# Edge loop of a graph layer: transposed masks made by ScalarE from a second layout of dst, another order of the work on VectorE, five gather slots

## The edit

A second layout of dst (`dstT`, with 4 x 128 edges of a block along the free axis) is made ahead of the launch and read in groups of four blocks, each row broadcast to 32 partitions. ScalarE makes the transposed mask of a block from it by two activations, |node - dst| and Relu(1 - that), where before TensorE transposed and ScalarE copied. TensorE's transposes go. VectorE's order becomes weigh(n), accumulate(n-1), logits(n+1), prepare(n+3), and `accumulate` takes the column register that `prepare` loaded. The gather slots go from four to five.

```diff
-    SL, ML = 4, 4
+    SL, ML = 5, 4
...
-    maskT = carve(2, P)
+    maskT = carve(ML, P)
...
+    dst_turned = carve(TURN_S, TURN_B, P, dt=I32)
...
+            def turned_load(i):
+                act.dma_start(dst_turned[:, i % TURN_S].rearrange("p b e -> p (b e)"), bcast(g["dstT"][i], 1, WIN)).then_inc(turned_in[i % TURN_S].sem, 16)
...
-            def mask_copy(n, s):
+            def distance(n):
+
+                if n % TURN_B == 0:
+                    turned_in[n // TURN_B % TURN_S].wait(act, 16 * (n // TURN_B // TURN_S + 1))
+                if n >= ML:
+                    act.wait_ge(dlog_ps, n - (ML - 1))
+                act.activation(maskT[:, n % ML, :], dst_turned[:, n // TURN_B % TURN_S, n % TURN_B, :], ACT.Abs, bias=node_of[:, n:n + 1]).then_inc(maskT_ps, 1)
+
+            def match(n):
 
                 act.wait_ge(maskT_ps, n + 1)
-                act.activation(maskT[:, s % 2, :], ps_s[s % 2][:, 0:P], ACT.Copy).then_inc(maskT_ready, 1)
+                act.activation(maskT[:, n % ML, :], maskT[:, n % ML, :], ACT.Relu, bias=ones[:, 0:1], scale=-1.0).then_inc(maskT_ready, 1)
...
             def body(n, s, ahead=2):
                 act.wait_ge(logits_ready, n + 1)
-                act.activation(ex_ps(s), lg[:, s % 2], ACT.Exp).then_inc(ex_ready, 1)
-                if ahead == 2 or n + 2 < BLOCKS:
-                    mask_copy(n + 2, s + 2)
+                act.activation(ex_ps(n), lg[:, n % 2], ACT.Exp).then_inc(ex_ready, 1)
+                if n + 2 < BLOCKS:
+                    match(n + 2)
+                if n + 3 < BLOCKS:
+                    distance(n + 3)
...
-            def turn(n, s):
-                pe.wait_ge(mask_ready, n + 1)
-                pe.transpose(ps_s[s % 2][:, 0:P], mask[:, n % ML].rearrange("p j w -> p (j w)"), ident[:, :]).then_inc(maskT_ps, 1)
-
             def node_logits(n, s):
                 pe.wait_ge(maskT_ready, n + 1)
+                pe.wait_ge(mask_ready, n + 1)
+                if n >= 2:
+                    pe.wait_ge(logits_ready, n - 1)
...
             def body(n, s, ahead=2):
                 if ahead == 2 or n + 1 < BLOCKS:
                     node_logits(n + 1, s + 1)
-                if ahead == 2 or n + 2 < BLOCKS:
-                    pe.wait_ge(logits_ready, n + 1)
-                    turn(n + 2, s + 2)
                 pe.wait_ge(w_ready, n + 1)
...
             def accumulate(n, s):
-                c = dve.value_load(column[0:1, at(n)], min_val=0, max_val=ACC_C - 2)
+                c = column_of.pop(n)
                 dve.wait_ge(block_ps, n + 1)
                 dve.wait_ge(block_done, n)
...
             def body(n, s, ahead=3):
-                logits(n, s)
-                if not isinstance(n, int) or n >= 1:
-                    accumulate(n - 1, (s + SL - 1) % SL)
                 weigh(n, s)
+                if n:
+                    accumulate(n - 1, (n - 1) % SL)
+                if n + 1 < BLOCKS:
+                    logits(n + 1, (n + 1) % SL)
                 if ahead == 3 or n + 3 < BLOCKS:
                     prepare(n + 3, s + 3)
```

More of the change, by code:

```diff
@@ L41 @@
 ACC_C = N_PAD // WIN + 1
-REGION = 15300
+TURN_B, TURN_S = 4, 2
+TURN_GROUPS = -(-BLOCKS // TURN_B)
+REGION = 17640
 WINDOWS = -(-N_NODES // WIN)
@@ L102, in at, with gps_layer @@
     return bass.ds(n * size, size)
-def gps_layer(nc, x, xT, src, dst, g_W, g_asrc, g_adst, g_bias, w_qkv, mem_kv, w_out, b_out, g_out, g_pre,
+def gps_layer(nc, x, xT, src, dst, dstT, g_W, g_asrc, g_adst, g_bias, w_qkv, mem_kv, w_out, b_out, g_out, g_pre,
               gamma, beta, Wr, br, W1, b1, W2, b2, out):
@@ L897, in main_stage @@
     bases = carve(BLOCKS, dt=I32)
+    node_of = bases.bitcast(F32)
     column = carve(BLOCKS + 1, dt=I32)
@@ L1053, in main_stage @@
         mix_out = [sem(f"mix_out{i}") for i in range(2)]
+        turned_in = [Since(x_in[1 + i], 16) for i in range(TURN_S)]
         ticks = g["ticks"]
@@ L1076, in main_stage, with ex_ps @@
         C_LAST = C0 + C_STEP * (X_GROUPS - 1)
-        def ex_ps(s):
-            return ps_p[s % 2][:, P:P + SUB * G_HEADS].rearrange("p (j h) -> p j h", h=G_HEADS)
+        def ex_ps(n):
+            return ps_p[n % 2][:, P:P + SUB * G_HEADS].rearrange("p (j h) -> p j h", h=G_HEADS)
         def carry_at(n, v):
@@ L1310, in _ @@
                 table_rows(n)
+            for i in range(TURN_S):
+                turned_load(i)
             act.memzero(xT_group[:, (X_GROUPS - 1) % XN].rearrange("p c n -> p (c n)")).then_inc(zeroed, 1)
@@ L1321, in _ @@
             act.memzero(acc[:, TAIL:LATE]).then_inc(zeroed, 1)
-            def mask_copy(n, s):
+            def distance(n):
[5 more added lines that the diff above has]
+            def match(n):
                 act.wait_ge(maskT_ps, n + 1)
-                act.activation(maskT[:, s % 2, :], ps_s[s % 2][:, 0:P], ACT.Copy).then_inc(maskT_ready, 1)
+                act.activation(maskT[:, n % ML, :], maskT[:, n % ML, :], ACT.Relu, bias=ones[:, 0:1], scale=-1.0).then_inc(maskT_ready, 1)
+                if n % TURN_B == TURN_B - 1 and n // TURN_B + TURN_S < TURN_GROUPS:
+                    turned_load(n // TURN_B + TURN_S)
             def body(n, s, ahead=2):
                 act.wait_ge(logits_ready, n + 1)
-                act.activation(ex_ps(s), lg[:, s % 2], ACT.Exp).then_inc(ex_ready, 1)
-                if ahead == 2 or n + 2 < BLOCKS:
-                    mask_copy(n + 2, s + 2)
+                act.activation(ex_ps(n), lg[:, n % 2], ACT.Exp).then_inc(ex_ready, 1)
[3 more added lines that the diff above has]
+                    distance(n + 3)
             def projections(n):
@@ L1383, in mixing @@
                     act.activation(s2[:, r], s1[:, r], ACT.Sqrt).then_inc(ss_sqrt, 1)
+            for n in range(3):
+                distance(n)
             for n in range(2):
-                mask_copy(n, n)
+                match(n)
             for n in range(FREE_FROM):
@@ L1424, in _ @@
             pe.wait_ge(bases_f_ready, 1)
+            pe.matmul(ps_s[1][:, 0:BLOCKS], ones[0:1, :], bases_f[0:1, 0, :], start=True, stop=True)
             pe.matmul(ps_s[0][:, 0:BLOCKS], ones[0:1, :], bases_f[0:1, 1, :], start=True, stop=True).then_inc(bases_ps, 1)
@@ L1432, in _ @@
                           start=True, stop=True).then_inc(drow_ps, 1)
-            def turn(n, s):
-                pe.wait_ge(mask_ready, n + 1)
-                pe.transpose(ps_s[s % 2][:, 0:P], mask[:, n % ML].rearrange("p j w -> p (j w)"), ident[:, :]).then_inc(maskT_ps, 1)
             def node_logits(n, s):
                 pe.wait_ge(maskT_ready, n + 1)
-                pe.matmul(ps_s[s % 2][:, 2 * P:2 * P + SUB * 8], maskT[:, s % 2, :],
+                pe.wait_ge(mask_ready, n + 1)
+                if n >= 2:
+                    pe.wait_ge(logits_ready, n - 1)
+                pe.matmul(ps_s[n % 2][:, 2 * P:2 * P + SUB * 8], maskT[:, n % ML, :],
                           dsel[:, n % ML].rearrange("p j c -> p (j c)"), start=True, stop=True).then_inc(dlog_ps, 1)
@@ L1453, in body @@
                     for h in range(G_HEADS):
-                        m = pe.matmul(ps_p[s % 2][h * WIN:(h + 1) * WIN, 0:HC], wts[:, s % 2, j, h, :],
+                        m = pe.matmul(ps_p[n % 2][h * WIN:(h + 1) * WIN, 0:HC], wts[:, n % 2, j, h, :],
                                       rows[:, s, j, h * HC:(h + 1) * HC], start=j == 0, stop=j == SUB - 1)
@@ L1527, in _ @@
             pe.wait_ge(here_ready, 1)
-            turn(0, 0)
-            turn(1, 1)
             node_logits(0, 0)
@@ L1674, in _ @@
             own.do(dve.tensor_scalar(here[:, 1, :], here[:, 0, :], -1.0, 1.0, ALU.mult, ALU.add))
+            own.do(dve.scalar_tensor_tensor(out=node_of, in0=here[:, 1, :], scalar=float(WIN), in1=ps_s[1][:, 0:BLOCKS], op0=ALU.mult, op1=ALU.add))
+            own.do(dve.scalar_tensor_tensor(out=node_of, in0=ps_s[0][:, 0:BLOCKS], scalar=-1.0, in1=node_of, op0=ALU.mult, op1=ALU.add))
+            own.do(dve.tensor_scalar(node_of, node_of, own_row[:, 0:1], -1.0, ALU.add, ALU.mult))
             dve.sem_inc(here_ready, 1)
@@ L1678, in _ @@
                 dve.wait_ge(table_out[i], 16 * XG * ((X_GROUPS + 1 - i) // 2))
+            column_of = {}
             def prepare(n, s):
-                c = dve.value_load(column[0:1, at(n)], min_val=0, max_val=ACC_C - 2)
+                c = column_of[n] = dve.value_load(column[0:1, at(n)], min_val=0, max_val=ACC_C - 2)
                 own.do(dve.tensor_scalar(t8[:, 0, :], drep[:, bass.ds(c, 1), :].squeeze(1), here[:, 0, at(n)], None, ALU.mult))
@@ L1692, in logits @@
                 dve.wait_ge(dlog_ps, n + 1)
-                d8 = ps_s[s % 2][:, 2 * P:2 * P + SUB * 8].rearrange("p (j c) -> p j c", c=8)
+                d8 = ps_s[n % 2][:, 2 * P:2 * P + SUB * 8].rearrange("p (j c) -> p j c", c=8)
                 own.do(dve.tensor_tensor(z, rows[:, s, :, G_HEADS * HC:ROW], d8[:, :, 0:4], ALU.add))
```

(18 more changed lines are left out.)

## What the kernel has to compute

```python
src = concatenate([_s, _d, loop]);  dst = concatenate([_d, _s, loop])   # sorted by dst; 6250 nodes
h = einsum('nd,hdf->nhf', x, W)                    # 6250 x 4 heads x 64
a_src = einsum('nhf,hf->nh', h, att_src);  a_dst = einsum('nhf,hf->nh', h, att_dst)
e = leaky_relu(a_src[src] + a_dst[dst], 0.2)
ex = exp(e - segment_max(e, dst)[dst])
alpha = ex / segment_sum(ex, dst)[dst]
out = segment_sum(h[src] * alpha[:, :, None], dst).reshape(N, H * Fh) + bias
```

## Where the time went without the edit

| what | before |
|---|---|
| time, median of 3 runs | 2902.95 us (2902.41 to 2916.94) |
| profiled execution, its own time | 2908.63 us |
| span of that profile | 2906.5 us |
| first and last block matmul (L1454) start | 99.6 us, 2602.0 us |
| busy: PE, DVE, ACT, POOL | 57%, 53%, 24%, 61% of the span |
| mean granted TensorE clock | 0.648 |
| DMA | 480.53 MB, mean 165 GB/s |

### Its profile

One profiled execution on the slowest core, in us unless ns is written; L12 is line 12 of the kernel. 1 busy time (PEld: TensorE's weight loads), 2 busy tenths in 40 slices (PEclk: granted clock), 3 DMA queues, 4 the chain that ended last, 5 costly groups with the idle time before them and its releaser, 6 DMA issues. The chain is left out here.

```text
span 2906.5 us, 56530 instructions
## 1 busy us (share of the span) xinstructions
PE 1658.3 (57%) x17359; PEld 1266.2 (44%) x17359; DVE 1536.7 (53%) x5813; ACT 688.3 (24%) x2082; POOL 1786.4 (61%) x1803
## 2 busy tenths in 40 slices
PE   6566654546666334443443455765765665557894
PEld 5334433434444223332332344544554554446783
DVE  5544445556666444544544555565564665453443
ACT  4222221112221112122122123233222242313220
POOL 1666666666666666666666666556666666654674
PEclk9666675655555555555555567677787677668997
DMA  9355555634454453365465467567656765547887
GB/s 296 109 162 166 164 159 147 177 97 124 121 155 116 116 128 103 96 184 146 109 177 153 133 188 215 171 190 225 184 159 201 220 200 155 158 124 204 239 236 206
DMA packets 317810, 480.53 MB, mean 165 GB/s; under 512 B 77670, under 2 KB 241592, under 8 KB 312892
## 3 DMA queue, kind: packets, MB, share of 16 engines
q0 software_dynamic: 90960, 237.28, 31.6%
q1 hardware_dynamic: 217420, 231.05, 25.7%
q10 hardware_dynamic: 9120, 8.49, 0.9%
HBM read 399.71 MB, written 110.47 MB: 176 GB/s over the span
## 5 line engine op out<-in xcount | busy, mean ns | idle before, releaser
L1264 POOL DMA_INDIRECT region<-node_table,src_idx x1612 | 1580.6, 981 | 919.5 <-remote 494.2
L1454 PE MATMUL ps_p<-region 128*32 128x65 f32 x12896 | 407.8, 293 | 779.2 <-DVE region L1702 600.9
L1454 PEld LDWEIGHTS ps_p<-region 128*32 128x32 f32 x12896 | 311.5, 153 | 888.4 <-DVE region L1702 675.9
L1710 DVE SCALAR_TENSOR_TENSOR acc<-ps_p,region,acc 128x65 f32 x806 | 192.9, 280 | 797.3 <-remote 744.5
L1330 ACT ACTIVATE ps_p<-region 128x16 f32<-128x16 f32 x403 | 75.5, 187 | 1041.4 <-DVE region L1696 535.3
L1326 ACT ACTIVATE region<-ps_s 128x128 f32<-128x128 f32 x403 | 111.5, 277 | 826.5 <-PE ps_s L1436 388.2
L1436 PE MATMUL ps_s<-ident,region 128*128 128x128 f32 x403 | 169.2, 420 | 227.2 <-DVE region L1696 128.1
L1702 DVE TENSOR_TENSOR region<-region,ps_p 128x512 f32<-128x512 f32 x403 | 273.4, 678 | 19.4 <-ACT ps_p L1330 16.0
L1440 PEld LDWEIGHTS ps_s<-region 128*128 128x128 f32 x806 | 213.7, 291 | 77.2 <-issue 50.9
L1436 PEld LDWEIGHTS ps_s<-ident,region 128*128 128x128 f32 x403 | 103.0, 256 | 247.9 <-DVE region L1696 139.7
L1440 PE MATMUL ps_s<-region 128*128 128x32 f32 x806 | 190.5, 326 | 7.1 <-issue 6.4
(11 more groups left out here) (371 smaller groups left out, 2659.5 us busy)
## 6 DMA issues: line engine op xcount, KB each, us to landing
region<-in_W_dram SPq DMA_DIRECT2D x84, 512.0 KB
expert_in<-run_rows SPq DMA_DIRECT2D x280, 130.0 KB
region<-node_table,src_idx POOLq DMA_INDIRECT x1612
acc<-in_W_dram SPq DMA_DIRECT2D x28, 512.0 KB
region<-expert_in SPq DMA_DIRECT2D x47, 260.0 KB
acc<-base_rows SPq DMA_DIRECT2D x13, 896.0 KB
qkv_rows<-region SPq DMA_DIRECT2D x49, 194.0 KB
y_rows<-acc SPq DMA_DIRECT2D x28, 256.0 KB
```

The costliest lines, as they stand in the source:

```text
L1264: pool.indirect_dma_start(out=rows[:, s, j, :], out_offset=None, in_=table[:, :], in_offset=bass.IndirectOffsetOnAxis(ap=src_idx[:, n * SU ...
L1454: m = pe.matmul(ps_p[s % 2][h * WIN:(h + 1) * WIN, 0:HC], wts[:, s % 2, j, h, :], rows[:, s, j, h * HC:(h + 1) * HC], start=j == 0, stop=j ...
L1710: m = dve.scalar_tensor_tensor(out=a, in0=ps_p[s % 2][:, 0:HC], scalar=here[:, k, at(n)], in1=a, op0=ALU.mult, op1=ALU.add)
```

## On the chip

The kernel now needs 0.85% more time.

The changed kernel is slower by a little under one per cent: 2931.18 us against 2905.61 us (medians of ten runs each), a ratio of 1.0085 with a 95% interval of 1.007 to 1.0099. The profiled execution spans 2923.1 us, before 2906.5 us.

The account below looks back on a forecast made before the run. GpSimd was taken to bound the edge loop; of about 413 us of removable waits, half, about 207 us, would go, giving 2695 us. Leaning a little to the fast side, it forecast 2680 us, between 2465 and 2850.

Parts of the forecast that it names:

- GpSimd paces the edge loop: Edge loop: GpSimd's gathers, issue gaps and 534.1 us of waits before blocks together take 2492 us, nearly the whole loop.
- seems tied to the gathers: Edge loop: block matmuls end before the gather does, yet GpSimd still stands 1.25 us; reason unknown, limits the fifth slot.
- two blocks share a pause, and half of that goes: GpSimd's waits, middle and likeliest case: release only when GpSimd pauses; about 207 us of 413 goes, giving 2695 us.
- third case: GpSimd's waits: every block keeps its pause, only the part above 1.25 us goes, about 30 us: 2870 us.
- The slower end: Edge loop: one release per block, logits behind accumulate, 0.28 us more ScalarE: 113 us, about 3015 us; slower 0.07.
- off the path: TensorE and ScalarE: removing transposes and adding about 0.28 us of ScalarE per block lies off GpSimd's path.

## Review

### Why the prediction was wrong

**What set the loop was read rightly.** The prediction held that GpSimd paces the edge loop, and that a block's release (its counter `block_ps` goes up, which frees a gather slot and lets VectorE accumulate) seems tied to the gathers. It is. In the kernel before, the matmuls of 392 of the 403 blocks are listed while GpSimd works on a gather, and their counter rose 3.7 us (median) behind the listed end; over all blocks the release came about 1.1 us behind the end of a burst, the four gathers of one block. The other 11 blocks met no gather, and ten of them were released within 0.1 us. With one gather per block instead of four, 401 blocks met none, and 399 of 403 were released within 0.1 us.

**That is also the main cause of the outcome.** The block matmuls are held while GpSimd gathers, so the order on VectorE and another slot have nothing to shorten: one block gets out per burst, before and after, about every 6.2 us. GpSimd's pause before a block added up to 534.1 us before and 571.0 us after.

**The step that failed** is "two blocks share a pause, and half of that goes". It took two blocks under way to mean two blocks let go in one pause. But the second block stands behind the first on TensorE: of the 32 matmuls of a block weighed at 1503.58 us, 19 began only with the release of the block before (1506.02 us), GpSimd's next burst began 0.5 us later, and the sum came one burst later still (1512.66 us). So the second block is caught by the next burst: from one burst's start to the next the changed kernel's counter rose once in 397 of 402 cases, and never twice. The prediction had this as its third case, every block keeping its pause, at 2870 us. Even that was 61 us too fast, since it took the part of the pauses above 1.25 us to go, and that part grew.

**The slower end came by another road than the one priced.** The prediction's way to a slower kernel was each block still waiting for one release, as it did, with the logits behind the accumulate and ScalarE's 0.28 us more per block in the chain; only the last was priced, at 113 us. ScalarE's work grew by more, about 0.50 us (two activations of 389 and 386 ns for a copy of 277 ns), but with the new masks alone, old order and four slots, the kernel took 1.0000 (0.999 to 1.0009) of the time of the kernel before. So there that work, and taking the transposes off TensorE, is off the path, as the prediction said in its sum. Whether the longer work on ScalarE adds to the loss in the new order no run shows.

**The loss comes from the order, and less from the slot.** With the old order put back and five slots the ratio to the kernel before was 1.0015 (1.0005 to 1.0025), with four slots and the new order 1.0033 (1.0021 to 1.0044), with both undone 1.0000; the changed kernel had 1.0062 on the chip of that last run and 1.0085 on the first. How the order costs is read from traces and was not tried by itself. In the new order the projection and mixing work of the block before stands between the release and the weighing on VectorE, and on TensorE the mixing matmuls (L1547) and the small matmul for the next logits (L1464) stand ahead of the block's, so that a late block misses the burst's end. A case in the timeline of the changed kernel (L1726 is the weighing, L1475 the block matmul, L1269 the gather):

```profile
755.87 1.09 DVE L1908 TENSOR_REDUCE q_sum<-acc 128x28 f32<-128x896 f32 x1
...
758.33 0.68 DVE L1726 TENSOR_TENSOR region<-region,ps_p 128x512 f32<-128x512 f32 x1
758.48 0.95 POOL L1269 DMA_INDIRECT region<-node_table,src_idx  x1 [0.30 <-issue]
...
759.12 1.06 PE L1547 MATMUL ps_x<-mmat_g,qT 128*128 128x256 f32 x2
...
759.97 0.47 PE L1464 MATMUL ps_s<-region 128*128 128x32 f32 x2
...
760.38 1.10 PE L1475 MATMUL ps_p<-region 128*32 128x65 f32 x32
...
761.77 0.95 POOL L1269 DMA_INDIRECT region<-node_table,src_idx  x1 [2.34 <-PE ps_p L1475]
```

The weighing ends at 759.01 and the burst at 759.43, the block's matmuls begin at 760.38, and GpSimd stands 2.34 us instead of about 1.4. Such waits for a block matmul itself went from 39.9 us in 23 cases to 102.1 us in 57, and they go with the order: with four slots and the new order they were 100.8 us in 55, with the old order put back 38.1 us in 21. One thing more lengthens VectorE's way to the weighing: the load of the column number in prepare hid behind the 0.68 us of weigh, and now follows a step of 0.17 us, so that 247.1 us of it are open (about 0.6 us a block), where it was 9.5 us, as the line of prepare's first step in the kernel before shows:

```profile
L1682 DVE TENSOR_SCALAR region<-drep,region 128x8 f32 x403 | 95.4, 237 | 13.1 <-issue 9.5
```

The fifth slot lets GpSimd issue twenty gathers before its first wait instead of sixteen, and since nothing is let go during them, the first accumulate starts at 114.44 us instead of 105.53; with four slots in the new order it was 108.8 us. That is 5 to 6 us of its share; where the rest of it goes the runs don't show.

### What to carry to other kernels

When several engines are let go in the same tenth of a microsecond, always one fixed time behind another engine's burst, take the burst for the clock, and look at the work that meets no burst before reordering what stands around it: here such blocks were released within 0.1 us, and a new order with one more slot gained nothing. What shorter bursts with all the gathers kept would bring, no run shows. A queue that lists its instructions as started tells little of when they are done; compare the counters that they raise. In a loop paced in that way, work moved ahead of the step that feeds the next release can make it miss one: GpSimd's waits for a late block went from 23 to 57.

### What the runs showed of the hardware

Matmuls of 32 columns by 65 stood while GpSimd issued twenty gathers on end, and several came through one by one, 1.4 to 2.8 us apart as listed, where 32 take 1.1 us otherwise. It made no difference which buffer they read (2948.08 us with one that no gather writes, against 2952.27 us for the same kernel reading the gathered rows). Nor did the gathers' transfers hold them: with one gather per block, 159 blocks ran while packets of a gather were on their way and no gather instruction was, and all were released within 0.1 us. The hold outlasts the last listed gather, by 1.1 us behind a burst of four and 3.1 us behind the first twenty; what in GpSimd's work causes it stays open.

The Trainium skill's page "SBUF — State Buffer", section "Who interferes with whom", says that "PE and ACT never wait on anyone". This case's runs do not agree for these matmuls: in the kernel before, 392 of 403 blocks met a gather instruction, and their counters rose 3.7 us late (median). The same section of the Trainium skill says that DMA transfers never contend with a compute engine, and with that the 159 blocks agree. Whether ports have a part in it, or the way the matmuls are issued, no run here tells.
